# Two PSUM banks in turn for the type rows of layer 0, one pair for the message products

### What does this kernel compute?

```python
def _rgcn_layer(X, W, root, bias, gamma, beta, src, dst, etype, inv_deg):
    h = jnp.einsum('ni,rio->rno', X, W)
    msg = h[etype, src] * inv_deg[:, None]
    agg = jax.ops.segment_sum(msg, dst, num_segments=X.shape[0])
    out = agg + X @ root + bias
    ...  # layer norm with gamma and beta
    out = jax.nn.elu(out)
    return out + X
...
cnt = cnt.at[dst, edge_type].add(1.0)
inv_deg = 1.0 / jnp.maximum(cnt[dst, edge_type], 1.0)
for l in range(DEPTH):
    X = _rgcn_layer(X, weights[l], roots[l], biases[l], ln_gamma[l], ln_beta[l], src, dst, edge_type, inv_deg)
```

### Which lines change?

The selector writes one of the two banks of `pw` (512 columns each) in turn, chosen by the bit of value four in the number of the visit. The count in `S_ready` starts four higher and all waits on it are raised by four, except the selector's own, which so asks for the visit before the previous one. Message products use the two banks `hp` for every tile, where they used `hp` and `pw` in turn; each bank now waits for ScalarE's copy of the same bank of the product before.

```diff
-        hps = ((hp[0][:], hp[1][:]), (pw[:, 0, :], pw[:, 1, :]))
+        type_rows = pw[:].rearrange("p k n -> p (k n)")
...
-            pe.sem_inc(s["S_ready"], 1)
+            pe.sem_inc(s["S_ready"], 1 + J)
...
-            def node_products(e, t, layer, before):
-
-                if before is not None:
-                    pe.wait_ge(s["h_out"], before * 2)
+            def node_products(e, t, layer, first=False):
+
                 pe.wait_ge(s["xnT_ready"], e + 1)
                 for b in range(2):
+                    if not first:
+                        pe.wait_ge(s["h_out"], e * 2 + (b - 1))
...
-                        m = nc.tensor.matmul(hps[t % 2][b], XT[:, k, columns_of(t)], rhs, start=k == 0, stop=k == KH - 1)
+                        m = nc.tensor.matmul(hp[b][:], XT[:, k, columns_of(t)], rhs, start=k == 0, stop=k == KH - 1)
...
             def four(t, c, at, v, landed_at):
 
                 for j in range(J):
-                    pe.wait_ge(s["S_ready"], v + (j + 2))
+                    pe.wait_ge(s["S_ready"], v + (J + j + 2))
...
                 pe.wait_ge(s["S_ready"], v + 1)
                 pe.sem_inc(s["passed"], 1)
-                nc.tensor.matmul(rowb[:], typ_rows[:, bass.ds(c * ROW, P)], inv_sel[:, t % 2, :, :].rearrange("p j n -> p (j n)"),
+                nc.tensor.matmul(type_rows[:, bass.ds((v & J) * P, J * P)], typ_rows[:, bass.ds(c * ROW, P)], inv_sel[:, t % 2, :, :].rearrange("p j n -> p (j n)"),
...
-                    nc.scalar.activation(hst[:, half, b * 512:(b + 1) * 512], hps[half][b], ACT.Copy).then_inc(s["h_out"], 1)
+                    nc.scalar.activation(hst[:, half, b * 512:(b + 1) * 512], hp[b][:], ACT.Copy).then_inc(s["h_out"], 1)
...
-                                           in1=rowb[:, j * P:(j + 1) * P], op0=ALU.is_equal, op1=ALU.mult,
+                                           in1=type_rows[:, bass.ds((w & J) * P + j * P, P)], op0=ALU.is_equal, op1=ALU.mult,
...
-                dve.wait_ge(s["S_ready"], w + (J + 1))
+                dve.wait_ge(s["S_ready"], w + (2 * J + 1))
```

More of the change, by code:

```diff
@@ L541, in _ @@
                     turn(t + 1, t + 1)
-                node_products(t, t, 0, t - 1 if t > 1 else None)
+                node_products(t, t, 0, t == 0)
                 if t >= LATE:
@@ L581, in messages @@
                     turn(e, t)
-                node_products(e, t, 1, e if t == 0 else e - 1)
+                node_products(e, t, 1)
             def first_layer():
@@ L637, in _ @@
                     if t > 0:
-                        node_products(e, t - 1, l + 1, e if t == 1 else e - 1)
+                        node_products(e, t - 1, l + 1)
                 e = l * NT + (2 * NT - 1)
                 turn(e, NT - 1)
-                node_products(e, NT - 1, l + 1, e - 1)
+                node_products(e, NT - 1, l + 1)
             lm = entry(pe, T_LM + L - 1, 0, MAXV)
```

### Where does the old version spend its time?

How to read it: one execution, slowest core, us unless ns; L and a number is a source line. 1 busy time by engine, 2 the same in 40 slices (tenths; PEclk the granted TensorE clock), 3 DMA queues, 4 the chain that set the end, 5 groups by cost and what they waited for, 6 DMA issues and landing times.

```text
span 2457.9 us, 39963 instructions
## 1 busy us (share of the span) xinstructions
PE 1999.8 (81%) x6390; PEld 1168.6 (48%) x6391; DVE 1329.5 (54%) x4801; ACT 223.9 (9%) x448; POOL 1542.9 (63%) x1632
## 2 busy tenths in 40 slices
PE   3589967778788879888899898988899798777775
PEld 2345544345555533445556534445566344444453
DVE  6673374445556632445666523445566334457777
ACT  2102200000011100000111100001111000000000
POOL 4300067777777147777777477777777477777772
PEclk8589969899999975688999956689999756778888
DMA  5002243344444143344444333444444433334341
GB/s 152 0 12 100 95 154 104 104 122 133 138 140 139 58 131 105 112 124 131 134 143 148 113 105 105 122 122 139 140 148 149 140 105 106 104 106 122 106 122 57
DMA packets 105952, 281.96 MB, mean 115 GB/s; under 512 B 30437, under 2 KB 41811, under 8 KB 105482
## 3 DMA queue, kind: packets, MB, share of 16 engines
q0 software_dynamic: 75264, 205.62, 29.3%
q10 hardware_dynamic: 19550, 62.97, 6.8%
q1 hardware_dynamic: 10972, 11.51, 1.6%
HBM read 220.61 MB, written 59.38 MB: 114 GB/s over the span
## 4 chain that ended last, share of the span: by engine, by line
PE 48%; issue 13%; POOL 12%; DMA 10%; DVE 9%; DVEq 3%; POOLq 1%; ACT 1%; ACTq 0%; SPq 0%
PE acc L565 29%; POOL ring L376 12%; DMA ring<-h_rows,idx 9%; PE hp L511 7%; PE pw L511 5%; PE acc L554 3%; DVEq L219 2%; PE acc L532 2%; DVE S L1129 1%; PE rowb L574 1%; DVE S L1063 1%; POOLq L219 1%; DVEq L1129 1%; PE pw L487 1%; PE acc L557 1%
## 5 line engine op out<-in xcount | busy, mean ns | idle before, releaser
L376 POOL DMA_INDIRECT ring<-h_rows,idx x1568 | 1496.9, 955 | 818.9 <-issue 776.7
L565 PE MATMUL acc<-ring,S 128*128 x3936 | 1302.1, 466 | 186.9 <-SPq L283 128.9
L565 PEld LDWEIGHTS acc<-ring,S 128*128 128x128 f32 x3936 | 778.1, 220 | 649.9 <-issue 569.4
L1142 DVE TENSOR_SCALAR S<-iota,ecol 128x128 f32<-128x128 f32 x1476 | 485.5, 369 | 662.0 <-PE acc L565 587.1
L1129 DVE SCALAR_TENSOR_TENSOR S<-iota,ecol,rowb 128x128 f32<-128x128 f32 x492 | 152.8, 346 | 185.1 <-PE acc L565 170.9
L511 PE MATMUL hp<-held,XT 128*128 128x512 f32 (+1 forms) x416 | 199.7, 625 | 2.5 <-ACT XT L656 2.5
L511 PE MATMUL pw<-held,XT 128*128 128x512 f32 (+1 forms) x384 | 184.4, 625 | 1.3 <-ACT XT L656 1.3
L554 PE MATMUL acc<-held,XT 128*128 128x256 f32 (+1 forms) x400 | 120.7, 430 | 58.4 <-issue 58.4
L738 ACT ACTIVATE work<-work 128x256 f32<-128x256 f32 x100 | 41.7, 417 | 1044.5 <-DVE work L1171 1041.3
L554 PEld LDWEIGHTS acc<-held,XT 128*128 128x128 f32 x400 | 81.4, 211 | 114.2 <-issue 105.9
L574 PE MATMUL rowb<-inv_sel,held 128*128 128x512 bf16 x123 | 49.5, 403 | 100.8 <-DVE S L1129 85.6
(11 more groups left out here) (259 smaller groups left out, 901.5 us busy)
## 6 DMA issues: line engine op xcount, KB each, us to landing
h_rows<-hst ACTq DMA_DIRECT2D x100, 512.0 KB
ring<-h_rows,idx POOLq DMA_INDIRECT x1568, 2.8
x_rows<-X ACTq DMA_DIRECT2D x1, 3200.0 KB, 10.1
held<-x_rows ACTq DMA_DIRECT2D x1, 3200.0 KB, 12.3
X<-x SPq DMA_DIRECT2D x1, 3072.0 KB
held<-weights SPq DMA_DIRECT2D x16, 128.0 KB, 3.5
held<-weights SPq DMA_DIRECT2D x4, 512.0 KB, 5.2
out<-X ACTq DMA_DIRECT2D x2, 1024.0 KB
```

What stands on the lines that cost most here:

```text
L376: pool.indirect_dma_start(ring[:, k, :], None, h_gather, bass.IndirectOffsetOnAxis(ap=idx[:, g * J + j:g * J + j + 1], axis=0)).then_inc(l ...
L565: nc.tensor.matmul(accs[t % 2][:, 0:D], S[:, at * J + j, :], ring[:, bass.ds((c + j) % SLOTS, 1), :].rearrange("p a d -> p (a d)"), start= ...
L1142: v.tensor_scalar(S[:, at * J + j, :], iota[:, t * P:(t + 1) * P], dst_c[:, bass.ds(c + j, 1)], inv_c[:, bass.ds(c + j, 1)], ALU.is_equal, ...
```

### How fast was the old version?

| what | value |
|---|---|
| median of 3 runs | 2465.06 us (2461.83 to 2467.58) |
| profiled execution, its time and its span | 2459.66 us, 2457.9 us |
| TensorE, VectorE, GpSimd, ScalarE busy | 81%, 54%, 63%, 9% of the span |
| message products of a visit, line 565 | 1302.1 us in all, mean 466 ns, four layers |
| selector of layer 0, line 574 | 123 matmuls, mean 403 ns; 85.6 us of TensorE's idle time before them is put down to VectorE's line 1129 |
| gathers, line 376 | 1568, mean 955 ns of GpSimd |
| gathers of layer 0 and of layer 1 | last one of layer 0 ends at about 810.5 us, first one of layer 1 begins at 889.25 us |

### What was predicted before the run?

The prediction took TensorE's selector waits for VectorE to bound the second half of layer 0, where TensorE falls behind the gathers. Some two thirds of 41.9 us would go: 2465 - 28 = 2437 us, range 2418 to 2456.

### Faster or slower?

The edit hardly moved the run time (+0.33%).

The changed kernel takes 2471.76 us (median of 6 runs) against 2462.26 us for the kernel before in the same comparison: a ratio of 1.0033, 95% interval 1.0018 to 1.0048. It is slower by about 9.5 us. The profiled execution of the changed kernel took 2467.20 us, its span is 2465.5 us.

A forecast was written before the change was run, and what follows sets the result against it.

The forecast's parts named there:

- TensorE loses 41.9 us in waits for VectorE's S tiles, and two thirds of them can go.: Layer 0, 600 to 905 us: 27 waits of TensorE's selector for VectorE's reads of the type-row bank; 28 us expected gain.
- In the first half of layer 0 this buys nothing, since the gathers set the pace there.: First half of layer 0: gathers set the pace, so no gain; TensorE falls behind them only in the second half.
- It runs early, its 0.39 us stays as work.: TensorE's selector of the next visit: needs only the visit before the present one, starts early, still costs its 0.39 us.
- All of it shortens the pause: GpSimd's 78.69 us idle before layer 1: the whole 28 us gain shortens it and reaches the end; at most about 53 us.
- The single pair of message banks should cost nothing.: Message products: no cost, as ScalarE's copy of bank 0 ends at 267.31 us, before the next tile's products at 270.34 us.
- The strongest way to the other side: Late tiles paced by VectorE's chain, no gain; 0.60 us copies exposed in 25 tiles: plus 15 us, 2480 us; slower 0.04.

### Why was the prediction wrong?

The prediction was 2437 us, 28 us faster; the kernel became 9.5 us slower. **The main cause of the slowdown** is that the number of the visit picks the bank, so both engines compute an address for each use. Added one at a time to the old order, the computed address on VectorE's reads cost 33.0 us (2496.67 against 2463.68 us) and the one on TensorE's selector 16.2 us (2479.88 us). The early selector wins part of that back, but not all: the changed kernel with its banks made constant (VectorE then reads a bank other than the one just written, so the fresh type rows are left out) took 2456.51 us, ratio 0.9969, against 1.0033 for the change itself. Picking the bank thus cost 0.64%, about 16 us, on top of a gain of about 7 us. So of the 37.5 us between the forecast and the measured change, about 21 us are gain that was not there and about 16 us a cost that was left out.

- **TensorE loses 41.9 us in waits for VectorE's S tiles, and two thirds of them can go.** This is the step that failed. The waits went, from 41.9 to 5.7 us between 600 and 905 us, but not the time. With the banks constant the early selector won only 7.2 us. In the late tiles (12 to 23) VectorE's own chain sets the pace: a layer norm, three visits, register loads and a loop entry follow one another for 13.55 us in one such tile before and for 13.65 us with the early selector at constant banks. TensorE's waits there were VectorE's chain seen from the other side.
- **In the first half of layer 0 this buys nothing, since the gathers set the pace there.** The little that was won was won there: the first twelve tiles took 251.5 us before and 244.7 us with the early selector at constant banks, the next eleven 157.3 and 155.7 us (one profile each).
- **"It runs early, its 0.39 us stays as work."** The early start was as described: with the selector's old wait put back into the changed kernel, it took 2514.25 us, 42 us more than with the early one. Most of that 42 us only covers costs that the change itself brought.
- **The cost that the prediction left out.** It counted no price for `(v & J) * P` and `(w & J) * P`. VectorE's register instructions at the S tiles went from 492 to 984 plus 123, and S tiles of a visit from 0.29 to 0.38 us apart (medians), although each takes 347 ns in both kernels. The eleven late tiles went from 14.30 to 15.14 us each, as a mean, which is 9.2 us in all, nearly the whole loss. On TensorE the arithmetic stands behind the wait: from the start of the last S tile to the selector it took 0.91 us with a computed address and 0.67 us before. The Trainium skill ("Perfetto Trace Analysis", section Sequencer Loop) describes a sequencer that reads one instruction after the other and starts executing control instructions itself. The trace agrees in so far as each S tile's register instructions stand in VectorE's queue ahead of it, and S tiles come 0.09 us further apart with one more of them.
- **A smaller cost, also left out.** Because the count in `S_ready` was raised and that in `inv_add` was not, VectorE computes one more number at the end of each visit (123 instructions). By estimate this is at most some 7 us (0.05 to 0.06 us a visit); it was not run alone, and it is contained in the 33.0 us, in the 16.2 us and in the run at constant banks.
- **"All of it shortens the pause" of 78.69 us before layer 1.** The pause follows layer 0, but the sign was wrong: it grew to 84.19 us, and it shrank to 67.79 us with the early selector at constant banks. Not all went through the pause: of the 9.6 us that layer 0 became longer, 4 us lay in the gathers ahead of it.
- **"The single pair of message banks should cost nothing."** Right: alone it took 2463.52 us against 2462.48 us, ratio 1.0002 (0.9993 to 1.0012).
- **The strongest way to the other side** named VectorE's chain as the pace of the late tiles, which was so. It put the loss on exposed copies of the message products, which did not occur; the loss came from the addresses.

Giving VectorE constant addresses by choosing the bank by the visit's place in its tile did not help as built: 2473.09 us, because TensorE then computed a bank and a wait inside the loop and waited as before for visits that share a bank (45.9 us from 340 to 600 us, 43.7 us in the kernel before). A build that alternates the banks with no address computed on either engine and uses the fresh rows was not tried, so whether the 7 us can be had is open. Two banks in turn at constant addresses were not run by themselves either; what they cost, if anything, is not shown.

### What carries over to other kernels?

Before a wait is taken away, follow the engine that is waited for through one whole period: if it is occupied from one end to the other, register loads and loop entry included, the waits are its pace and not a loss. A buffer picked by a run-time number is not free: the address is computed at each use, and it counts most between short operations and behind a wait. Price it alone, with an address that is computed but always the same. Compare the register instructions of the two traces line by line as well: a raised count can add one too.

### What did the runs show of the hardware?

- A second register instruction ahead of each of four 347 ns operations of VectorE moved them from 0.29 to 0.38 us apart, although the operations did not become longer. Over 123 visits, with the old order, the kernel with these instructions took 33.0 us longer, which includes one further register instruction at the end of each visit.
- The idle time of VectorE ahead of a tile's second visit (2.98 to 3.06 us in the tiles shown) holds three register loads with their arithmetic, and a loop entry. The profile put it down to TensorE in the kernel before, and to "issue" once TensorE was early. The share of busy time, 54% of the span and 62% from 600 to 870 us before, hides it, since register instructions are not counted as busy.
- Register arithmetic behind a semaphore wait in TensorE's queue moved the selector from 0.68 to 0.90 us after the start of the S tile that it waits for (medians).
